# Two attention layers over 64 graphs: the attention of the last eight graphs turned by TensorE, and one output product moved forward

## The chip, the cores and the metric

The kernel runs on one core of one Trainium2 chip. The metric is the device time of one execution in microseconds. Of the kernel before there are three timed runs and one profiled execution.

## The reference

There are 64 graphs of 128 nodes, each node with a row of 384 float32 values, and an adjacency matrix of 128 x 128 for each graph. Two layers of attention with 12 heads of 32 follow one another:

```python
h = jnp.maximum(_layernorm(x), 0.0)
x = x + layer0(h, adj)      # q, k, v projections with bias; scores/sqrt(32) + beta*adj,
                            # masked where adj is 0; softmax; probs @ v
h = jnp.maximum(_layernorm(x), 0.0)
x = x + layer1(h, adj)      # scores/sqrt(384) + 2*adj; softmax; probs @ v; @ Wo.T + bo
```

Graphs do not mix. Only the second layer has an output product (`@ Wo.T`), and for it the attention, whose rows are nodes, must be turned so that its columns lie on the partitions.

## The kernel before

**Passes and steps.** A pass `k` is one graph in one layer: passes 0 to 63 are the first layer, 64 to 127 the second. In the text "graph 127" is pass 127, the last one. All engines run the same loop over steps `t`, from -4 to 137, each with its own list of what it does in a step, and each pass moves through the stages at fixed distances: scores at step `k+4` (`SCORE`), exponentials and the high part of the probabilities at `k+5` (`EXP`), the low part at `k+6` (`LOW`), the product of probabilities and values at `k+7` (`ATTEND`), division and split of the attention at `k+8` (`LATE`), output product and residual at `k+9` (`OUT`), store at `k+10` (`STORE`). Semaphores tie the engines together; there is no planner, and the order on each engine is that in which its `step` function lists the calls.

**Precision.** Values are held as a float16 high part plus a float16 low part (`hi` is a rounded copy, `lo` the difference), and each product is three float16 matmuls (high x high, high x low, low x high). So everything that is turned is turned twice, once for each part.

**From step 128 on** no projections are left. TensorE then does in each step the scores of `t-4` (L1018, up to step 131), `attend(t-7)` (L1035: 36 small matmuls into the bank `ps_o`) and `project_out(t-9)` (L1064: a bias row and nine matmuls into the bank `ps_qk`). VectorE does `reciprocals`, `guard` and `normalise` of `t-8` (L775 to L801), then the twelve heads of `scores_and_tops` of `t-4` (L751), `attn_low(t-8)` (L812) and `finish(t-9)` (L822, which frees `ps_qk`). ScalarE does `exp_last` and `exp_first` of `t-5` (L572, L579), `attn_high(t-8)` (L602), `high_last` and `high_first` of `t-5` (L587, L593). GpSimd does `scaled_tops` and `shift` of `t-5` (L418, L411), `low_last` and `low_first` of `t-6` (L430, L424).

**The queue of SyncE.** It issues every DMA, in program order, and an issue that waits holds up all behind it. In a drain step these are `store(t-10)` (L277, 192 KB), `turn_probs(t-6, low)` (L289), `turn_attn(t-8)` (L300) and `turn_probs(t-5, high)` (L289). A `turn_probs` is a transposing DMA of 128 x 1536 float16 values, `turn_attn` one of 128 x 768 (high and low part of the attention of one graph). There are two buffers of turned probabilities: `high_last` of a graph waits until both transposes of the graph two before have landed (L586), and each transpose waits until the attend of the graph two before has ended.

**The attention of graphs 120 to 127** is written by `normalise` to the bank `ps_turn`, since that bank, in which TensorE turns the rows of the normalised input in earlier steps (`turn_rows`, L1053, from the buffer `h_rows`), is not needed any more. ScalarE copies the high part from there to `attn16`, VectorE subtracts to get the low part, and the DMA turns both into `attnT`, on which `project_out` waits.

Of the kernel before, what the change touches and what calls it, by code (L numbers as in the profile page):

```python
# [8 lines left out]
ALU = mybir.AluOpType  # L9
ACT = mybir.ActivationFunctionType  # L10
# [6 lines left out]
D = HEADS * HD  # L17
KT = D // P
GRAPHS = 64
PASSES = 2 * GRAPHS  # L20
# [14 lines left out]

LOAD, STAT, ROOT, TURN, SPLIT = 11, 9, 6, 5, 4
SCORE, EXP, LOW, ATTEND, LATE, OUT, STORE = 4, 5, 6, 7, 8, 9, 10
ON_VECTOR, ROWED_O = GRAPHS + 8, PASSES - 12
W_Q, W_K, W_V, W_O = range(4)
FETCHED = [2, 0, 1, 5, 3, 4, 6]  # L40
DMA = 16
# [5 lines left out]
def layer_of(k):  # L47

    return k // GRAPHS if 0 <= k < PASSES else None


def two_layers(nc, x, adj, weights, q_bias, k_bias, v_bias, beta, v1_bias, o_bias, out):
# [5 lines left out]
    with ExitStack() as ctx:  # L58
        def sb(name, shape, dt=F32):
            return ctx.enter_context(nc.sbuf_tensor(name, shape, dt))  # L60

        def sem(name):
            return ctx.enter_context(nc.semaphore(name))

        def bank(name):
            return ctx.enter_context(nc.psum_tensor(name, [P, 512], F32))
# [20 lines left out]
        h_rows = sb("h_rows", [P, 2, D])  # L87
# [12 lines left out]
        attnT = sb("attnT", [P, 2, 2, KT, P], F16)  # L100
# [7 lines left out]
        ps_turn = bank("ps_turn")  # L108
# [61 lines left out]
        s_y = sem("s_y")  # L170
        s_sum = sem("s_sum")
        s_attn = sem("s_attn")
        s_attn_hi = sem("s_attn_hi")
        s_attn_lo = sem("s_attn_lo")
        s_attnT = [sem("s_attnT0"), sem("s_attnT1")]
        s_xo = sem("s_xo")
        s_last = sem("s_last")
# [13 lines left out]
        def on_vector(k):  # L191

            return k < ON_VECTOR
# [4 lines left out]

        def attn_of(k):

            if k + LATE >= PASSES:
                return heads(ps_turn[:, 0:D])
            return heads(ps_o[:, 0:HEADS * VW])[:, :, 0:HD]

        def turned(k):
# [11 lines left out]
        def heads(rows):  # L217
            return rows.rearrange("p (h d) -> p h d", h=HEADS)

        def tiles(rows):  # L220
            return rows.rearrange("p (t k) -> p t k", t=KT)
# [12 lines left out]
        def _(sp):  # L234
# [57 lines left out]
            def turn_attn(k):  # L292

                sp.wait_ge(s_attn_lo, k + 1 - GRAPHS)
                sp.nop(nofuse=True)
                if layer_of(k - 2) == 1:

                    sp.wait_ge(s_last, k - 1 - GRAPHS)
                    sp.nop(nofuse=True)
                sp.dma_start_transpose(attnT[:, k % 2].rearrange("p a t q -> p (a t) q"),  # L300
                                       attn16[:, k % 2].rearrange("p a d -> p (a d)")).then_inc(s_attnT[k % 2], DMA)
# [27 lines left out]
            def step(t):  # L329
                if t + LOAD >= 3 * BG and layer_of(t + LOAD) is not None:  # L330
                    load_rows(t + LOAD)
                if t % BG == 0 and BG <= t and layer_of(t + BG) is not None:
                    load_adj(t // BG + 1)
                if layer_of(t - OUT) == 0:
                    store(t - OUT)
                if layer_of(t - STORE) == 1:
                    store(t - STORE)
                if layer_of(t - LATE) == 1 and layer_of(t) == 1:
                    turn_attn(t - LATE)
                if layer_of(t - LOW) is not None:  # L340
                    turn_probs(t - LOW, 1, s_lo_first, s_lo_last)
                if layer_of(t - LATE) == 1 and layer_of(t) is None:
                    turn_attn(t - LATE)
                if layer_of(t - EXP) is not None:
                    turn_probs(t - EXP, 0, s_hi_first, s_hi_last)

# [169 lines left out]
        def _(act):  # L516
# [78 lines left out]

            def attn_high(k):

                act.wait_ge(s_attn, k + 1 - GRAPHS)
                if layer_of(k - 2) == 1:

                    act.wait_ge(s_attnT[k % 2], DMA * ((k - GRAPHS) // 2))
                nc.scalar.activation(heads(attn16[:, k % 2, 0, :]), attn_of(k), ACT.Copy).then_inc(s_attn_hi, 1)  # L602
# [65 lines left out]
        def _(dve):  # L668
# [123 lines left out]
            def normalise(k):  # L792

                sums, r = heads(ps_o[:, 0:HEADS * VW])[:, :, 0:HD], recip[:, :].unsqueeze(2).to_broadcast([P, HEADS, HD])
                if layer_of(k) == 1:

                    dve.wait_ge(s_keep, k - GRAPHS + 1)
                    if layer_of(k - 1) == 1:

                        dve.wait_ge(s_attn_lo, k - GRAPHS)  # L800
                    nc.vector.tensor_tensor(attn_of(k), sums, r, ALU.mult).then_inc(s_attn, 1)  # L801
                else:
                    dve.wait_ge(s_recip, k + 1)
                    if k >= RING:

                        dve.wait_ge(s_store[k % RING], DMA * (k // RING))
                    nc.vector.tensor_tensor(heads(y[:, k % RING, :]), sums, r, ALU.mult).then_inc(s_y, 1)

            def attn_low(k):

                dve.wait_ge(s_attn_hi, k - GRAPHS + 1)
                nc.vector.tensor_tensor(heads(attn16[:, k % 2, 1, :]), attn_of(k), heads(attn16[:, k % 2, 0, :]),  # L812
                                        ALU.subtract).then_inc(s_attn_lo, 1)

# [140 lines left out]
        def _(pe):  # L955
            pe.wait_ge(s_consts, 4)

            def turn(rows, dst):
                for t in range(KT):
                    ins = nc.tensor.transpose(dst[:, P * t:P * (t + 1)], rows[:, P * t:P * (t + 1)], ident[:, :])  # L960
                return ins
# [73 lines left out]
            def attend(k):  # L1035

                pe.wait_ge(s_probsT[k % 2], 2 * DMA * (k // 2 + 1))
                if layer_of(k) == 1 and on_vector(k):
                    pe.wait_ge(s_v_rest, k + 1 - GRAPHS)
                elif layer_of(k) == 1:  # L1040
                    pe.wait_ge(s_v_lo, k + 1 - ON_VECTOR)

                if layer_of(k - 1) == 0:
                    pe.wait_ge(s_y, k)
                elif layer_of(k - 1) == 1:
                    pe.wait_ge(s_attn if k - 1 + LATE >= PASSES else s_attn_lo, k - GRAPHS)
                for h in range(HEADS):
                    for m, (a, b) in enumerate(((0, 0), (0, 1), (1, 0))):
                        ins = nc.tensor.matmul(ps_o[:, VW * h:VW * (h + 1)], probsT[:, k % 2, a, h, :],  # L1049
                                               vals[:, k // BG % 2, k % BG, b, h, :], start=(m == 0), stop=(m == 2))  # L1050
                ins.then_inc(s_o, 1)

            def turn_rows(k):  # L1053
# [7 lines left out]
                    pe.wait_ge(s_hT_lo, k)  # L1061
                turn(h_rows[:, k % 2, :], turned(k)).then_inc(s_hT, 1)

            def project_out(k):  # L1064

                pe.wait_ge(s_attnT[k % 2], DMA * ((k - GRAPHS) // 2 + 1))
                if layer_of(k + OUT) is not None:

                    pe.wait_ge(s_qk_lo, 2 * (k + OUT) + 1)
                else:  # L1070

                    pe.wait_ge(s_out, k - GRAPHS)
                row = bias_rows[:, 1, :] if k >= ROWED_O else None
                split_product(ps_qk[:, 0:D], lambda a, kt: attnT[:, k % 2, a, kt, :],
                              lambda a, kt: weight(1, W_O, a, kt), row).then_inc(s_last, 1)
# [4 lines left out]
            def step(t):  # L1080
                if t < 0:
                    return
                scored = layer_of(t - SCORE) is not None
                if t == 0:

                    pe.wait_ge(s_w_lo, 1)
                    pe.wait_ge(s_rows, 3)
                if t == GRAPHS:

                    pe.wait_ge(s_w_low, len(weights) - 2)  # L1090
                    pe.wait_ge(s_rows, 5)
                if layer_of(t) is not None:
                    project_values(t)
                    project(t, 0)
                if scored and layer_of(t) != 0:
                    score(t - SCORE)
                for g in {2: (4, 5), 3: (6, 7)}.get(t, ()):
                    turn_rows(g)
                if layer_of(t) is not None:
                    project(t, 1)  # L1100
                if scored and layer_of(t) == 0:
                    score(t - SCORE)
                if layer_of(t - ATTEND) is not None:
                    attend(t - ATTEND)
                if layer_of(t - OUT) == 1:
                    project_out(t - OUT)
                for k in {0: (), 1: (), 2: (), 3: (8,)}.get(t, (t + TURN,)):
                    if layer_of(k) is not None:
                        turn_rows(k)

            program(step)


# [24 lines left out]
```

## Time and profile before

| what | value |
|---|---|
| median of three runs | 997.9 us (997.04 to 1000.77) |
| profiled execution, its own time | 997.38 us |
| span of its instructions | 995.7 us |
| TensorE busy, whole span | 940.6 us (94%) |
| VectorE / ScalarE / GpSimd busy | 855.9 / 865.2 / 877.5 us |
| share of the 16 DMA engines, main queue | 92.6% |
| mean granted TensorE clock | 0.985 |

Times in the profile count from the first instruction of the span. "PE" is TensorE, "PEld" its weight loads, DVE is VectorE, ACT ScalarE, POOL GpSimd, SP SyncE, and "SPq" an instruction of SyncE's queue. The granted clock is TensorE's, as a share of 2.4 GHz. The DMA share is the mean busy share of the core's 16 DMA engines and can lie above 1 in a short stretch.

### The profile page before, as it was taken

The page shows a single profiled execution, that of the slowest core. Times are in us where ns is not written, and L with a number is a line of the kernel's source. Part 1 is how long each engine was busy: PE and PEld are TensorE (multiplying, and loading weights), DVE is VectorE, ACT ScalarE, POOL GpSimd, SP SyncE. Part 2 cuts the span into 40 slices and gives each one's busy share as a digit, 9 for nine tenths or more (in the row PEclk, how much of TensorE's full clock was granted, in tenths as well). Part 3 has the DMA queues.
Part 4 walks back from the last instruction along what each step waited for, and adds up shares of the span by engine and source line. Part 5 has one row for each costly group of instructions (what it writes and reads, how often), then busy time and mean ns, then how long its engine had stood idle before and what let it go on. Part 6 is the DMA issues. An engine that isn't in the chain of part 4 may idle for free.

```text
span 995.7 us, 38551 instructions
## 1 busy us (share of the span) xinstructions
PE 940.6 (94%) x13708; PEld 620.5 (62%) x13708; DVE 855.9 (86%) x4438; ACT 865.2 (87%) x1865; POOL 877.5 (88%) x900
## 2 busy tenths in 40 slices
PE   4899999999999999998989999999999999999855
PEld 2566666666666666665656666666666666666532
DVE  5589999999989999989888999889998989988852
ACT  4699999999999999989788888888888888887770
POOL 3679999999999999999899999999999999997780
PEclk9999999999999999999999999999999999999978
DMA  9158999999999999998999999999999999899795
GB/s 299 51 113 176 190 191 200 195 190 196 189 186 184 185 207 186 187 188 158 186 166 184 189 179 185 201 187 175 188 185 191 187 186 182 171 167 162 143 194 114
DMA packets 510598, 179.01 MB, mean 180 GB/s; under 512 B 458308, under 2 KB 510408, under 8 KB 510408
## 3 DMA queue, kind: packets, MB, share of 16 engines
q1 hardware_dynamic: 510408, 176.56, 92.6%
q8 instruction: 109, 1.79, 0.8%
q14 instruction: 81, 0.66, 0.2%
HBM read 38.09 MB, written 25.17 MB: 64 GB/s over the span
## 4 chain that ended last, share of the span: by engine, by line
PE 67%; POOL 12%; DMA 7%; SPq 4%; DVE 4%; issue 3%; ACT 3%; DVEq 0%; POOLq 0%; ACTq 0%
PE ps_qk L969 26%; PE ps_v L969 23%; PE ps_o L1049 8%; DMA probsT<-probs 6%; PE ps_s L1031 5%; POOL probs L430 3%; POOL probs L424 3%; PE ps_turn L960 3%; POOL scores L411 3%; SPq L289 2%; DVE scores L751 2%; POOL rstd L400 1%; POOL y L436 1%; SPq L300 1%; ACT scores L572 1%
## 5 line engine op out<-in xcount | busy, mean ns | idle before, releaser
L751 DVE CUSTOM_DVE_ANT_0 scores<-ps_s,bias 128x128 f32<-128x128 f32 x1536 | 340.4, 284 | 0.1
L969 PE MATMUL ps_qk<-hT,w 128*128 128x512 f16 x1152 | 269.5, 379 | 0.5 <-DVE qk L726 0.5
L572 ACT ACTIVATE scores<-scores,log_top 128x128 f32<-128x128 f32 x768 | 237.4, 392 | 5.5 <-POOL log_top L418 4.5
L430 POOL TENSOR_TENSOR probs<-scores,probs 128x768 f16<-128x768 f32 x128 | 210.6, 1645 | 10.2 <-ACT probs L587 5.2
L424 POOL TENSOR_TENSOR probs<-scores,probs 128x768 f16<-128x768 f32 x128 | 211.4, 1652 | 5.1
L969 PE MATMUL ps_v<-w,hT 128*128 128x384 f16 x1152 | 212.9, 331 | 0.7 <-issue 0.7
L411 POOL TENSOR_TENSOR scores<-scores,top 128x768 f32<-128x768 f32 x128 | 188.2, 1470 | 10.9 <-DVE top L751 10.3
L969 PEld LDWEIGHTS ps_qk<-hT,w 128*128 128x128 f16 x1152 | 112.8, 98 | 123.4 <-DVE qk L726 0.8
L1049 PE MATMUL ps_o<-vals,probsT 128*128 128x33 f16 x4608 | 137.0, 178 | 25.6 <-DMA probsT<-probs 19.6
L969 PEld LDWEIGHTS ps_v<-w,hT 128*128 128x128 f16 x1152 | 114.3, 99 | 68.2 <-issue 5.8
L1049 PEld LDWEIGHTS ps_o<-vals,probsT 128*128 128x128 f16 x4608 | 129.3, 96 | 37.2 <-DMA probsT<-probs 25.5
L969 PE MATMUL ps_v<-hT,w 128*128 128x256 f16 x1116 | 143.0, 273 | 0.0
L751 DVE DVE_READ_ACCUMULATOR2_ANT top<- 128x1 f32 x1536 | 127.3, 83 | 0.0
L579 ACT ACTIVATE scores<-scores,log_scale 128x768 f32<-128x768 f32 x128 | 118.9, 929 | 5.3 <-POOL scores L411 5.3
L969 PEld LDWEIGHTS ps_v<-hT,w 128*128 128x128 f16 x1116 | 102.3, 98 | 33.9 <-DVE vals L709 9.0
L587 ACT ACTIVATE probs<-scores 128x768 f16<-128x768 f32 x128 | 107.4, 839 | 4.7 <-DMA probsT<-probs 2.6
L969 PE MATMUL ps_qk<-w,attnT 128*128 128x384 f16 x576 | 109.9, 338 | 0.0
L593 ACT ACTIVATE probs<-scores 128x768 f16<-128x768 f32 x128 | 106.2, 830 | 0.0
L1031 PEld LDWEIGHTS ps_s<-qk 32*128 32x128 f16 x4608 | 65.4, 93 | 45.1 <-issue 44.5
L530 ACT ACTIVATE h_rows<-xin,neg_mean,rstd 128x384 f32<-128x384 f32 x128 | 89.1, 699 | 4.4 <-POOL neg_mean L404 4.4
L1031 PE MATMUL ps_s<-qk 32*128 32x128 f16 x4608 | 87.2, 215 | 3.9 <-DVE top L751 3.9
L969 PEld LDWEIGHTS ps_qk<-w,attnT 128*128 128x128 f16 x576 | 54.0, 100 | 33.7 <-issue 5.8
(82 smaller groups left out, 1357.8 us busy)
## 6 DMA issues: line engine op xcount, KB each, us to landing
xin<-in_x_dram SPq DMA_DIRECT2D x64, 192.0 KB, 3.2
x<-y SPq DMA_DIRECT2D x64, 192.0 KB, 3.6
xin<-x SPq DMA_DIRECT2D x64, 192.0 KB, 3.1
out_dram<-y SPq DMA_DIRECT2D x64, 192.0 KB, 3.7
adj_in<-in_adj_dram SPq DMA_DIRECT2D x32, 256.0 KB, 3.6
probsT<-probs SPq DMA_TRANSPOSE x256
scores<-in_L_gnn_Wv_dram SPq DMA_DIRECT2D x2, 576.0 KB, 6.5
scores<-in_L_gnn_Wq_dram SPq DMA_DIRECT2D x2, 576.0 KB, 6.4
```

What stands on the lines that cost most here:

```text
L411: nc.gpsimd.tensor_tensor(t, t, top[:, k % (2 * RING), 0:SHIFTED].unsqueeze(2).to_broadcast([P, SHIFTED, P]), ALU.subtract).then_inc(s_shi ...
L424: nc.gpsimd.tensor_tensor(probs[:, k % 2, 1, 0:SHIFTED], scores[:, k % RING, 0:SHIFTED], probs[:, k % 2, 0, 0:SHIFTED], ALU.subtract).then ...
L430: nc.gpsimd.tensor_tensor(probs[:, k % 2, 1, SHIFTED:HEADS], scores[:, k % RING, SHIFTED:HEADS], probs[:, k % 2, 0, SHIFTED:HEADS], ALU.su ...
L530: nc.scalar.activation(h_rows[:, k % 2, :], rows_of(k), ACT.Identity, bias=neg_mean[:, b, r:r + 1], scale=rstd[:, b, r:r + 1]).then_inc(s_ ...
L572: ins = nc.scalar.activation(t, t, ACT.Exp, bias=log_top[:, k % RING, j:j + 1])
L579: nc.scalar.activation(t, t, ACT.Exp, bias=log_scale[:, 0:1]).then_inc(s_exp_first, 1)
L587: nc.scalar.activation(probs[:, k % 2, 0, SHIFTED:HEADS], scores[:, k % RING, SHIFTED:HEADS, :], ACT.Copy) \
L593: nc.scalar.activation(probs[:, k % 2, 0, 0:SHIFTED], scores[:, k % RING, 0:SHIFTED, :], ACT.Copy) \
L751: ins = nc.vector.tensor_tensor_reduce(scores[:, k % RING, h, :], ps_s[:, j, P * u:P * (u + 1)], bias[:, k // BG % 2, k % BG, :], SCALES[l ...
L969: ins = nc.tensor.matmul(dst, stationary(a, t), moving(b, t), start=(row is None and t == 0 and n == 0), stop=(t == KT - 1 and n == 2))
L1031: ins = nc.tensor.matmul(ps_s[:, j, P * u:P * (u + 1)], qk16[rows, b, 0, a, u, tokens], qk16[rows, b, 1, c, u, tokens], start=(n == 0), st ...
L1049: ins = nc.tensor.matmul(ps_o[:, VW * h:VW * (h + 1)], probsT[:, k % 2, a, h, :], vals[:, k // BG % 2, k % BG, b, h, :], start=(m == 0), s ...
```

## The change

For graphs 120 to 127 (`DRAINED` = 120 and up):

- `normalise` writes the attention to `h_rows`, in SBUF, instead of to `ps_turn`.
- TensorE turns it, three float32 transposes of 128 x 128 into `ps_turn` (`turn_attn` of TensorE, new), after it has waited for `normalise`, and for the low part of the graph before to be read out of `ps_turn`.
- `attn_high` and `attn_low` read the turned attention from `ps_turn` and write `attnT` directly. SyncE's `turn_attn` is gone for these graphs, and `project_out` waits for `attn_low` instead of for a DMA.
- TensorE's order in the steps from 128 on was scores, attend, output product. It becomes scores, turn, output product, attend. In step 134 the output product of graph 126 stands ahead of the attend of 127; before it was in step 135.

```diff
+DRAINED = PASSES - LATE
         def attn_of(k):
-            if k + LATE >= PASSES:
-                return heads(ps_turn[:, 0:D])
+            if k >= DRAINED:
+                return heads(h_rows[:, k % 2, :])
...
                     turn_probs(t - LOW, 1, s_lo_first, s_lo_last)
-                if layer_of(t - LATE) == 1 and layer_of(t) is None:
-                    turn_attn(t - LATE)
...
             def attn_high(k):
+                if k >= DRAINED:
+                    act.wait_ge(s_attn_turn, k + 1 - DRAINED)
+                    act.wait_ge(s_last, k - 1 - GRAPHS)
+                    nc.scalar.activation(attnT[:, k % 2, 0], tiles(ps_turn[:, 0:D]), ACT.Copy).then_inc(s_attn_hi, 1)
+                    return
...
             def normalise(k):
+                    if k >= DRAINED + 2:
+                        dve.wait_ge(s_attn_turn, k - 1 - DRAINED)
...
             def attn_low(k):
                 dve.wait_ge(s_attn_hi, k - GRAPHS + 1)
+                if k >= DRAINED:
+                    nc.vector.tensor_tensor(attnT[:, k % 2, 1], tiles(ps_turn[:, 0:D]), attnT[:, k % 2, 0],
+                                            ALU.subtract).then_inc(s_attn_lo, 1)
+                    return
...
             def attend(k):
-                    pe.wait_ge(s_attn if k - 1 + LATE >= PASSES else s_attn_lo, k - GRAPHS)
+                    pe.wait_ge(s_attn if k > DRAINED else s_attn_lo, k - GRAPHS)
...
+            def turn_attn(k):
+                pe.wait_ge(s_attn, k + 1 - GRAPHS)
+                if k > DRAINED:
+                    pe.wait_ge(s_attn_lo, k - GRAPHS)
+                turn(h_rows[:, k % 2, :], ps_turn).then_inc(s_attn_turn, 1)
...
             def project_out(k):
-                pe.wait_ge(s_attnT[k % 2], DMA * ((k - GRAPHS) // 2 + 1))
+                if k >= DRAINED:
+                    pe.wait_ge(s_attn_lo, k + 1 - GRAPHS)
+                else:
+                    pe.wait_ge(s_attnT[k % 2], DMA * ((k - GRAPHS) // 2 + 1))
...
-                if layer_of(t - ATTEND) is not None:
-                    attend(t - ATTEND)
-                if layer_of(t - OUT) == 1:
-                    project_out(t - OUT)
+                if layer_of(t) is not None:
+                    if layer_of(t - ATTEND) is not None:
+                        attend(t - ATTEND)
+                    if layer_of(t - OUT) == 1:
+                        project_out(t - OUT)
+                else:
+                    if layer_of(t - LATE) == 1:
+                        turn_attn(t - LATE)
+                    if layer_of(t - OUT) == 1 and t - OUT != PASSES - 2:
+                        project_out(t - OUT)
+                    if t - ATTEND == PASSES - 1:
+                        project_out(PASSES - 2)
+                    if layer_of(t - ATTEND) is not None:
+                        attend(t - ATTEND)
```

## Rows read from the trace of the kernel before

**Rows 1.** Busy time by stretch: window, length, engines (instructions), clock, DMA share, GB/s

```profile
944.00:983.00 39.00, 22.00 (x345) 13.49 (x346) 19.32 (x105) 19.32 (x42) 23.66 (x20) 0.78 1.00 178
905.00:943.00 38.00, 35.45 (x541) 22.97 (x540) 31.43 (x187) 31.19 (x70) 28.54 (x29) 1.00 0.90 158
```

**Rows 2.** DMA issues from 944 to 983 us: count, KB each, median us to landing

```profile
out_dram<-y SPq DMA_DIRECT2D x6, 192.0 KB, 3.5
probsT<-probs SPq DMA_TRANSPOSE x11
attnT<-attn SPq DMA_TRANSPOSE x7, 3.0
```

**Rows 3.** Busy time by stretch, short stretches

```profile
988.00:990.00 2.00, 0.37 (x2) 0.21 (x3) 0.00 (x0) 0.00 (x0) 0.00 (x0) 0.98 0.80 196
994.00:995.00 1.00, 0.00 (x0) 0.00 (x0) 0.00 (x0) 0.00 (x0) 0.00 (x0) 1.00 0.54 197
949.00:954.00 5.00, 4.54 (x82) 2.76 (x82) 0.86 (x4) 4.12 (x9) 4.84 (x5) 0.66 1.14 196
```

**Rows 4.** SyncE in order of time: start, duration, line, what

```profile
944.29 1.43 SPq L289 DMA_TRANSPOSE probsT<-probs  x1
```

**Rows 5.** GpSimd in order of time; in brackets the idle time before

```profile
945.04 0.20 POOL L418 TENSOR_SCALAR log_top<-top 128x6 f32<-128x6 f32 x1
...
950.08 0.20 POOL L418 TENSOR_SCALAR log_top<-top 128x6 f32<-128x6 f32 x1
...
956.16 0.20 POOL L418 TENSOR_SCALAR log_top<-top 128x6 f32<-128x6 f32 x1 [1.14 <-DVE top L751]
...
971.04 1.64 POOL L424 TENSOR_TENSOR probs<-scores,probs 128x768 f16<-128x768 f32 x1
```

**Rows 6.** The chain of waits that ended last: start, duration, engine and line

```profile
974.77 5.04 DMA probsT<-probs
...
979.85 1.21 PE ps_o L1049 x36
...
984.40 0.14 DVE recip L779
...
985.00 0.58 DVE ps_turn L801
...
986.82 2.76 DMA attnT<-attn
...
989.63 0.34 PE ps_qk L966
989.96 2.82 PE ps_qk L969 x9
...
992.88 0.56 DVE y L822
```

**Rows 7.** TensorE in order of time; in brackets the idle time before

```profile
948.93 1.21 PE L1049 MATMUL ps_o<-vals,probsT 128*128 128x33 f16 x36 [5.33 <-DMA probsT<-probs]
...
974.28 1.06 PE L1049 MATMUL ps_o<-vals,probsT 128*128 128x33 f16 x36 [1.98 <-DVE ps_turn L801]
975.19 0.32 PE L966 MATMUL ps_qk<-bias_rows,ones 128*128 128x384 f16 x1
975.35 1.62 PE L969 MATMUL ps_qk<-w,attnT 128*128 128x384 f16 x9
```

**Rows 8.** Turns of the rows: in order of time, and in the chain of waits

```profile
10.33 1.51 PE L960 MATMUL ps_s<-ident,h_rows 128*128 128x128 f32 x6 [10.33 <-ACT h_rows L530]
...
898.70 0.49 PE L960 MATMUL ps_turn<-ident,h_rows 128*128 128x128 f32 x3
...
898.87 0.33 PE ps_turn L960 x3
```

**Rows 9.** VectorE in order of time

```profile
944.25 0.57 DVE L801 TENSOR_TENSOR ps_turn<-ps_o,recip 128x384 f32<-128x384 f32 x1
```

**Rows 10.** Groups by line: count, busy us, mean ns, idle before

```profile
L602 ACT ACTIVATE attn<-ps_turn 128x384 f16<-128x384 f32 x8 | 3.9, 483 | 18.0 <-DVE ps_turn L801 18.0
```

More of the change, by code:

```diff
@@ L172, in two_layers @@
         s_attn = sem("s_attn")
+        s_attn_turn = sem("s_attn_turn")
         s_attn_hi = sem("s_attn_hi")
```

## The prediction

> **What bounds the kernel now.** I read four views in this order: busy shares by stretch, the DMA issues of the same stretch, the order of time engine by engine, and the chain of waits over the last 20 us. The change touches only graphs 120 to 127 of the second layer, whose attention is finished from step 128 on, when no projections are left. I call steps 128 to 137 the drain; it begins near 939 us.
>
> Up to 943 us TensorE is busy 35.45 of 38 us, and it sets the pace. From 944 to 983 us it is busy 22 of 39 us while the 16 DMA engines have a share of 1.00 [rows 1]. In those 39 us SyncE issued 11 transposes of probabilities (p), 7 of attention (a) and 6 stores (s) [rows 2]. A store alone costs 0.54 us of all engines (994 to 995 us); one attention transpose and one store together cost 2 x 0.80 = 1.6 us (988 to 990 us), so a = 1.07 [rows 3]. The 39.0 us then give p = (39.0 - 7 x 1.07 - 6 x 0.54)/11 = 2.57; taking p = 2a instead gives a = 1.23, p = 2.47. So the middle of the drain is paced by DMA: SyncE's queue goes from transpose to transpose without a break, and the low transpose of graph 127, whose operand GpSimd had ready at 971.04 + 1.64 = 972.7, is issued only at 974.77 and landed at 979.81 [rows 5, 6]. The attend of 127 starts there, at 979.85. From then on the chain is serial: attend, output product of 125, finish, normalise, ScalarE's high part, VectorE's low part, the attention transpose (2.76 us), output product, finish, store, 15.85 us up to 995.7 [rows 6].
>
> **What the change removes.** Eight attention transposes leave SyncE's queue. Five of them (120 to 124) stood ahead of the last probability transpose. The way from first data (944.29 + 1.2 = 945.5) to 979.8 was 34.3 us; less 5 x (1.07 to 1.23) it is 28.1 to 28.9, so by DMA work alone the last one lands at 973.6 to 974.4.
>
> The next thing late is GpSimd. Its drain step (scaled tops, shift, two low parts) repeats in 950.08 - 945.04 = 5.04 us when nothing holds it; from 956.16 it was held, first by 1.14 us for VectorE's tops [rows 5]. The step of 128 is the same as before, because the product of 119 and the attend of 121 find their operands ready. Unheld from there, the low parts of 123, 124, 125, 126 end at 950.0, 955.0, 960.05, 965.1; those of 127 need no shift beside them but wait for ScalarE's high parts, which wait for the landing of 125 at 964.8: they end at 968.8. With issue 0.15 after and 4.6 to land (the low transpose of 122 was issued at 944.29 and its attend began at 948.93 [rows 4, 7]), 126 lands at 969.85 and 127 at 973.6. I call the start of the attend of 126 U: 969.85 by GpSimd, and up to 970.4 if I lay nine p (2.52 each) and four s one behind another from 945.5. I take U = 970.1. Before, U was 974.28 [rows 7]: 4.2 us gained, with bounds 3.9 and 4.4 (and 4.9, if a transpose lands in 4.1 us, now that none of the attention follows close behind it).
>
> **What it adds.** Eight turns of three transposes. The trace has this very form for the rows: 0.49 us for three, 0.33 in the chain of waits [rows 8]. The longest stretch of them, at the program's start, is six in 1.51 us, so three are 0.75 by it, and 1.5 is my upper bound. I take 0.49, because the ones at 898 us read the same rows and write the same bank. VectorE's multiply (0.57 us [rows 9]) now ends in SBUF rows, and ScalarE's and VectorE's split read the same bank as before and write tiles instead of rows: the shapes are the same, so I take 0, with 0.1 us each way as bounds.
>
> The added wait is on TensorE: the turn of k waits for its normalise, and the output product of k-1 and the attend of k+1 stand behind it. The attend needed that normalise before too, to have its bank free. What is new is that product and turn lie in the loop attend, normalise, turn, product, attend: 0.05 + 0.33 + 1.64 (product, until the next may start) + 1.06 + 0.05 + 1.18 = 4.3 us [rows 6 to 8], under GpSimd's 5.04, so hidden; where TensorE runs at its lower clock it is not (second rival). ScalarE waits one turn longer in front of its high parts, and has (19.32 - 2 x 0.48)/4 = 4.6 us of work in a step (four whole steps and two copies more lie in 944 to 983 us [rows 1, 10]): hidden, but by 0.4 us only.
>
> **The end, from U.** Times after U, with TensorE at full clock. Attend 1.06, wait 0.05, normalise chain 1.18: 2.3. Turn: 2.85. Product of 125 starts at 2.7, ends at 4.45 (0.16 + 1.62 with its bias row [rows 7]); finish of 125 at 5.05. Only then is the bank free for the product of 126, the one moved forward: 5.1 to 6.9. The attend of 127 stands behind it: 6.75 to 7.8, at 976.85, and no longer behind its transpose (973.6 to 974.4). Normalised 9.05, turned 9.6, high part 10.1, low part 10.7, finish of 126 at 11.2. Product of 127: to 13.0 at full clock, to 14.4 at half (0.34 + 2.82 = 3.16, the price of the last one before [rows 6]). Finish 0.65, store and end 2.26: 15.9 or 17.3. The granted clock was 0.66 over 949 to 954 us, after TensorE had been idle for 5.33 us [rows 3, 7]; in the tail it has only its 0.5 us of turns to do in the 3.5 us ahead of the last product, which is a shorter idle stretch, so I take the mean, 16.6.
>
> The move taken by itself: without it the attend of 127 would start at 974.5, 2.4 us earlier, and the product and finish of 126 would come into the tail and cost 0.7 us there. So the move costs 1.7 us of the gain, for the reason that it is placed ahead of an attend whose operands now come early. Bounds: +2.4 if TensorE idles in the tail anyway, -0.7 if the last transpose lands late.
>
> **Sum.** End at 970.1 + 16.6 = 986.7 against 995.7: -9.0 us. Of it 4.2 lie before U, 4.8 behind (21.4 became 16.6). The profiled execution took 997.38; the median of the three runs is 997.9, 0.5 above. 997.38 - 9.0 + 0.5 = **988.9 us**.
>
> **The skill against the rows.** Over the drain an attention transpose costs 1.07 to 1.23 us of DMA for 0.197 MB, where the store of as many bytes costs 0.54 [rows 2, 3]. The Trainium skill, page "Advanced Engine Details and Errata", section "X-Bar Transpose (TRN2)", says that transposing DMAs are as fast as ordinary ones. The trace does not agree. By the rule, five transposes would give back 2.7 us, not 5.8; U would be 971.6 and the end 988.2, so 990.4 us.
>
> **Rivals.**
> *The pace of the drain stays.* The DMA engines' time may lie in stalls and in queueing that fewer transposes don't remove (the slice 949 to 954 us shows a share of 1.14 [rows 3]), or ScalarE, with 0.4 us of cover, takes over at the old pace. Then U stays 974.28 and only the tail gains: 974.28 + 16.6 = 990.9, -4.8, or **993.1 us**. Against it: SyncE issued back to back and GpSimd was held.
>
> *TensorE's loop at half clock.* If TensorE, waiting for GpSimd, falls to 1.2 GHz for the whole drain, the loop is 0.05 + 0.75 + 3.2 + 1.21 + 0.05 + 1.2 = 6.5 us, with turns of 1.5 us 7.25. It starts from the end of the normalise of 121 at 944.25 + 0.57 = 944.82 [rows 9]. Five rounds bring that of 126 to 977.3 or 981.1. Behind it the tail at this price: turn 0.8, product 3.2, finish 0.6, product 3.25, attend 1.25, normalise 1.2, turn 0.8, high 0.5, low 0.6, finish 0.5, product 3.25, finish 0.65, end 2.26 = 18.9, or 20.4 with the long turns. The end is 996.2 or 1001.5: slower by 0.5 to 5.8, about **1001.1 us**. It decides from a loop of 6.4 us on. For it: the drain before had a mean granted clock of 0.78 [rows 1]. Against it: in the changed drain the longest wait of TensorE is about 1.3 us a step, against 5.33 before.
> The Trainium skill, page "TensorE: Matmul & The Clock Gate", section "Part 4: PE-mode transpose", says that transposes don't count as busy for that gate; by the rule the turns don't help to hold the clock, which speaks for this rival, and at 0.33 us of 5 it is little.
>
> *The move costs nothing, or all comes sooner.* If the transpose of 127 lands as late as the product of 126 ends, all stands as in the sum, and the end is the same; if U comes at 969.4, its lowest bound, with full clock to the end, it is 985.3, **987.5 us**.
>
> **Chances.** Forecast (987.5 to 991) 0.62; pace stays, whole or in part (991 to 994) 0.24; still faster 0.10; half clock 0.04. The range is 986.5 to 994: at its top the case in which only the tail gains. A change under 0.5% (5 us) can't be told from none. Faster by more, that is under 992.9: 0.62 + 0.10 + half of the second case = 0.85; within 0.5%: 0.12; slower: 0.03.
>
> **What would show it.** Right: no attention transpose in SyncE's queue from 944 us; low parts on GpSimd 5.0 us apart up to 965; the attend of 126 near 970; the attend of 127 released by the product of 126, not by DMA; about 10 us from its start to the end. Wrong: attends still waiting for DMA with a share of 1.0; clock under 0.8 over 950 to 975 us; turns over 1 us; ScalarE's high parts late, so that GpSimd waits for them.

## The result, and the profile after

The changed kernel took 992.87 us in the median of ten runs (989.81 to 996.64), the kernel before, beside it, 997.85 (996.72 to 1000.9). The ratio is 0.9957, 95% interval [0.9942, 0.9972]: 4.3 us faster (2.8 to 5.8), where 9.0 were forecast. The profiled execution took 991.44 us with a span of 989.7. The prediction was wrong in size: the median lies in its range (986.5 to 994), but the forecast of 988.9 lies under every one of the ten runs, and half the gain is missing.

The page of the changed kernel, first its head and then the last part of the chain that ended last (start, duration, engine and line; in the changed file L982 is the product of before's L969, L979 its bias row, L1062 the attend, L973 a turn, L835 finish):

```profile
span 989.7 us, 38582 instructions
PE 942.7 (95%) x13732; PEld 624.0 (63%) x13732; DVE 856.1 (86%) x4438; ACT 865.4 (87%) x1865; POOL 878.0 (89%) x900
```

```profile
965.58 2.38 PE ps_qk L982 x9
967.96 0.91 PE ps_o L1062 x36
...
970.91 1.46 PE ps_qk L982 x9
972.38 0.91 PE ps_o L1062 x36
...
975.32 1.48 PE ps_qk L982 x9
...
976.89 0.57 DVE y L835
...
977.92 1.46 PE ps_qk L982 x9
979.38 0.91 PE ps_o L1062 x36
...
981.62 0.56 PE ps_turn L973 x3
...
984.22 2.60 PE ps_qk L982 x9
```

In this profile most steps are as forecast. The attention transposes are gone from the end of the chain [rows 6]. The last attend, at 979.22, is released by the product of 126 (977.92 to 979.38) and not by a landing. The products of 125 and 126, ahead of it, cost 1.48 and 1.46 us, that of 127, at half clock, 2.60. Two things are not as forecast. The attend of 126, at 972.21, was released by the product of 124 and not by a landing. And the product of 123 ran at half clock too (2.38), after the attend of 124 had waited 0.77 us for a landing. GpSimd ran without a hold:

```profile
947.64 0.20 POOL L418 TENSOR_SCALAR log_top<-top 128x6 f32<-128x6 f32 x1
...
952.69 0.20 POOL L418 TENSOR_SCALAR log_top<-top 128x6 f32<-128x6 f32 x1
...
957.73 0.20 POOL L418 TENSOR_SCALAR log_top<-top 128x6 f32<-128x6 f32 x1
...
962.77 0.20 POOL L418 TENSOR_SCALAR log_top<-top 128x6 f32<-128x6 f32 x1
```

That is GpSimd in order of time: 5.04 us a step, three times, where before the third row came 6.1 us after the second [rows 5].

To compare, I count from the start of the drain, the first `log_top` row that has 3.4 us of idle time before it (939.15 in the trace before, 941.76 here). By that count the drain went from 56.55 to 47.94 us, 8.6 less, nearly the 9.0 of the sum. But the way up to it was 2.6 us longer, and the timed gain is half. So either the part ahead of the drain had grown, or this one profile showed the drain at its best.

### The profile page after: what moved, and what is told of

It is laid out like the page before. It is cut to its first block, busy times and chain, and to the rows that moved or that the text cites. A ratio compares the mean times of both kernels' runs of the same rounds, so it can differ in the third digit from the quotient of the medians.

```text
span 989.7 us, 38582 instructions
## 1 busy us (share of the span) xinstructions
PE 942.7 (95%) x13732; PEld 624.0 (63%) x13732; DVE 856.1 (86%) x4438; ACT 865.4 (87%) x1865; POOL 878.0 (89%) x900
## 4 chain that ended last, share of the span: by engine, by line
PE 70%; POOL 11%; DMA 6%; issue 4%; ACT 3%; DVE 3%; SPq 2%; DVEq 0%; POOLq 0%; ACTq 0%
PE ps_qk L982 27%; PE ps_v L982 24%; PE ps_o L1062 9%; DMA probsT<-probs 6%; PE ps_s L1044 6%; PE ps_turn L973 3%; POOL probs L424 3%; POOL probs L430 3%; POOL scores L411 3%; SPq L291 1%; DVE scores L757 1%; ACT scores L572 1%; PE ps_v L979 1%; POOL rstd L400 1%; POOL y L436 1%
## 5 line engine op out<-in xcount | busy, mean ns | idle before, releaser
L982 PE MATMUL ps_qk<-hT,w 128*128 128x512 f16 x1152 | 270.2, 380 | 0.3 <-DVE qk L732 0.3
L982 PE MATMUL ps_v<-w,hT 128*128 128x384 f16 x1152 | 213.0, 331 | 0.6 <-issue 0.6
L982 PEld LDWEIGHTS ps_qk<-hT,w 128*128 128x128 f16 x1152 | 112.9, 98 | 123.7 <-issue 1.5
L982 PEld LDWEIGHTS ps_v<-w,hT 128*128 128x128 f16 x1152 | 114.1, 99 | 68.3 <-issue 5.6
L1062 PE MATMUL ps_o<-vals,probsT 128*128 128x33 f16 x4608 | 137.0, 178 | 12.1 <-DMA probsT<-probs 12.0
L1062 PEld LDWEIGHTS ps_o<-vals,probsT 128*128 128x128 f16 x4608 | 129.6, 96 | 23.4 <-DMA probsT<-probs 16.3
L982 PE MATMUL ps_v<-hT,w 128*128 128x256 f16 x1116 | 142.9, 273 | 0.0
L982 PEld LDWEIGHTS ps_v<-hT,w 128*128 128x128 f16 x1116 | 102.4, 98 | 33.6 <-DVE vals L715 8.0
L982 PE MATMUL ps_qk<-w,attnT 128*128 128x384 f16 x576 | 107.4, 333 | 0.0
L973 PE MATMUL ps_turn<-ident,h_rows 128*128 128x128 f32 x384 | 67.3, 285 | 12.1 <-DVE h_rows L810 8.1
```

What stands on the lines that cost most here:

```text
L982: ins = nc.tensor.matmul(dst, stationary(a, t), moving(b, t), start=(row is None and t == 0 and n == 0), stop=(t == KT - 1 and n == 2))
```

## The experiments

Three theories stood against one another. A: the part ahead of the drain scatters. B: the new build slows it. C: the drain itself scatters, through the clock of TensorE.

**The changed kernel again**, with no edit.

> The changed kernel once more, unchanged. The sum of the prediction was made for the drain, and in the two profiles the drain (from GpSimd's scaled tops of graph 123, the row with 3.4 us of idle time before it, to the end) went from 56.55 us (939.15 to 995.7) to 47.94 us (941.76 to 989.7), -8.6, while the 939 us ahead of it were 2.6 us longer. Theory A (the part ahead of the drain scatters from execution to execution, and the ten timed runs caught more of it): this profile shows a drain of 47.5 to 49 us again, and a start of the drain anywhere from 938 to 943 us; ratio 0.990 to 0.997. Theory C (the drain itself scatters, by the clock of TensorE and by landings): the start of the drain stays within 1 us of 941.8 and the drain is between 48 and 54 us.

Measured: 993.35 us, ratio 0.9951 [0.9928, 0.9974]. The drain began at 938.25 and took 53.15 us. The chain of waits over its end:

```profile
964.40 5.47 DMA probsT<-probs
...
969.92 1.12 PE ps_o L1062 x36
...
972.37 0.90 PE ps_turn L973 x3
973.27 0.32 PE ps_qk L979
973.59 2.90 PE ps_qk L982 x9
...
976.58 0.57 DVE y L835
...
977.28 0.48 PE ps_qk L979
977.76 2.88 PE ps_qk L982 x9
980.64 0.96 PE ps_o L1062 x36
...
982.92 0.56 PE ps_turn L973 x3
...
985.20 0.48 PE ps_qk L979
985.67 2.90 PE ps_qk L982 x9
```

All three last products are in the chain and cost 2.9 us each; in the first profile the first two cost 1.46. That, the bias rows (0.48 for 0.32) and the first turn (0.90 for 0.55) make 21.5 us from the attend of 126 to the end, as much as before the change (21.4), in place of 17.5. What TensorE did before its clock fell, in order of time, with the idle time in brackets:

```profile
969.92 1.11 PE L1062 MATMUL ps_o<-vals,probsT 128*128 128x33 f16 x36 [1.78 <-DMA probsT<-probs]
972.37 0.90 PE L973 MATMUL ps_turn<-ident,h_rows 128*128 128x128 f32 x3 [1.34 <-DVE h_rows L810]
```

It waited 1.78 us for the landing of 126, did the attend, and waited 1.34 for its normalise. In the first profile the attend of 126 did not wait for a landing, and the turn behind it cost 0.55. So theory C holds for the length of the drain, though not for its start, which it had within 1 us of 941.8. A holds beside it for the start, which moved from 941.8 to 938.3 with the same kernel. The first profile was the second fastest of its ten timed runs (991.44 us); this one (993.16) lies near the median of its twelve.

**One unused semaphore in the kernel before.**

```diff
+        s_attn_turn = sem("s_attn_turn")
```

> The kernel before with one more semaphore declared, at the place where the change declares it, and never used; nothing else differs, so every later semaphore has another number. Theory B (the new build, by its numbering of semaphores or its placement, makes the part ahead of the drain slower): drain starts 2 to 4 us later than 939.15 and the ratio is 1.002 to 1.004. Theory A: ratio 0.999 to 1.001 over the rounds, the drain is 56.5 us, and its start lies anywhere from 938 to 942 us.

Measured: 997.96 us, ratio 0.9993 [0.9972, 1.0014]; the drain 55.9 us, its start at 945.10, later than I had allowed. The profiled execution was the slowest of the twelve (1002.68 us). Theory B falls by the ratio, as far as it lay in the semaphore, and the start of the drain scatters by 6 us with a kernel that does the same. In the changed kernels it lay between 937.5 and 941.8.

**The product of 126 back in step 135.**

```diff
-                    if layer_of(t - OUT) == 1 and t - OUT != PASSES - 2:
+                    if layer_of(t - OUT) == 1:
                         project_out(t - OUT)
-                    if t - ATTEND == PASSES - 1:
-                        project_out(PASSES - 2)
```

> The changed kernel with the output product of graph 126 back in step 135, behind the turn of 127; the attend of 127 then stands behind the product of 125. By my sum the attend of 127 starts 2.4 us earlier relative to that of 126 (or when its transpose lands, about 4.2 us after the start of the attend of 126), and the tail behind it is 0.7 us longer: 1.0 to 1.7 us less than the changed kernel's drain, 46.2 to 47 us, ratio to before 0.2% lower than that of the changed kernel. Rival (the move is right, since the product of 126 and its finish fill time in which TensorE waits): the drain is 0.5 to 1 us longer than the changed kernel's.

Measured: 988.22 us, ratio 0.9898 [0.9869, 0.9927]. The direction is as expected, the size is not: 0.53% under the changed kernel measured beside it, and not 0.2%. The drain is 47.6 us, 0.6 over what was expected, since the product of 125 ran at half clock. The wait for the landing of 126 is as long as in the changed kernel (1.81 us), but the clock came back sooner. The second profile of this kernel, taken for the table further down, shows the same, the attends and products from 126 on in order of time:

```profile
969.88 1.07 PE L1062 MATMUL ps_o<-vals,probsT 128*128 128x33 f16 x36 [1.58 <-DMA probsT<-probs]
...
972.84 3.05 PE L982 MATMUL ps_qk<-w,attnT 128*128 128x384 f16 x9
975.67 1.16 PE L1062 MATMUL ps_o<-vals,probsT 128*128 128x33 f16 x36
...
978.72 1.63 PE L982 MATMUL ps_qk<-w,attnT 128*128 128x384 f16 x9
...
981.32 1.62 PE L982 MATMUL ps_qk<-w,attnT 128*128 128x384 f16 x9
```

Here the attend of 127 follows the slow product at once, and the granted clock is 1.00 again from 977 us on. With the product moved TensorE waits 0.81 us for the bank in that place, the product of 126 still runs at half clock, and then that of 127 too.

**The product of 126 behind the attend of 127.** The changed kernel with the product directly behind that attend, and on VectorE `finish(126)` ahead of `attn_low(127)`.

```diff
+                    if t - OUT == PASSES - 2:
+                        finish(t - OUT)
                     if late == 1:
                         attn_low(t - LATE)
-                    if layer_of(t - OUT) == 1:
+                    if layer_of(t - OUT) == 1 and t - OUT != PASSES - 2:
                         finish(t - OUT)
...
+                    if layer_of(t - ATTEND) is not None:
+                        attend(t - ATTEND)
                     if t - ATTEND == PASSES - 1:
                         project_out(PASSES - 2)
-                    if layer_of(t - ATTEND) is not None:
-                        attend(t - ATTEND)
```

> The changed kernel with the output product of graph 126 directly behind the attend of 127 and ahead of the turn of 127, and the finish of 126 ahead of the low part of 127 on VectorE, so that the bank is free sooner. By my sum: the attend of 127 starts with the landing of its transpose, 4.2 to 4.6 us after the attend of 126 began instead of 7.0; the product of 126 runs while VectorE normalises; the last product starts right behind the low part of 127. Drain 44.0 to 45.5 us against 47.9, ratio 0.3% under that of the changed kernel. Rival: TensorE is not what the tail waits for, and it is the same as the changed kernel within 0.5 us.

Measured: 988.33 us, ratio 0.989 [0.9857, 0.9922], drain 47.24 us, 1.7 over what was expected. The ratio is 0.61% under that of the changed kernel, where 0.3% was expected, so the rival falls. Its products of 125 and 126 cost 2.88 and 1.81 us in the chain, so that the attend of 127 began 6.3 us after that of 126, and not 4.2 to 4.6. It can't be told from the kernel with the product back.

**TensorE's waits filled.** If the clock is what scatters, work in the waits must hold it up. The matmuls write a bank that nothing reads.

```diff
+            def fill(n):
+                for _ in range(n):
+                    nc.tensor.matmul(ps_v[:, 0:D], weight(1, W_O, 0, 0)[:, 0:P], weight(1, W_O, 0, 1), start=True, stop=True)
...
+                        if t - ATTEND == PASSES - 2:
+                            fill(5)
                         attend(t - ATTEND)
+                        if t >= PASSES + 3:
+                            fill(6)
```

and `fill(8)` ahead of the last product: 37 matmuls in all. In the changed order:

> The changed kernel, with TensorE given work to do where it waits in the last steps: after each attend from step 131 on six matmuls of 128x384 into a bank that nothing reads any more, five ahead of the attend of 126, eight ahead of the last output product; their results are used by nobody. In the two profiles of the changed kernel the drain took 47.9 and 53.15 us; in the second one the products of 125, 126 and 127 cost 2.9 us each in the chain of waits, and not 1.46, and all three are in the chain. Theory C (the clock of TensorE falls in its waits, and the chain pays for it, by chance of when): the granted clock stays near 1.0, the products are 1.5 us each, the drain is 45.5 to 47.5 us, the timed median is 3 to 5 us under the changed kernel's 993 and the runs lie closer together. Rival (late landings make both): the clock may stay high, but the median is 992 to 995 us.

With the product back:

> The same filling with the output product of 126 back in step 135. It tells how much of the 4.8 us between the changed kernel (993) and the one with the product back (988.2) is clock, and how much is the order itself, for which my sum had 1.0 to 1.7 us. Theory C: with the filling it gains 0 to 2 us only on the one without (986 to 988), so that the two orders, both filled, differ by 1 to 2 us. Rival (the order costs 4 to 5 us whatever the clock does): 983 to 984.

With the product behind the attend:

> The filling with the product of 126 directly behind the attend of 127 and the finish of 126 ahead of the low part of 127 (five matmuls ahead of the last product, none directly behind the attend of 127). Theory C: drain 44 to 45.5 us, median 984.5 to 986.5. Rival: as without filling, 988.

With the product back nothing is laid in ahead of the last product, so these are 29 matmuls and not quite the same filling. With the product behind the attend there are 28.

Measured side by side: 989.95 us, ratio 0.9926 [0.9906, 0.9947]; 986.66 us, 0.9902 [0.9882, 0.9922]; 986.81 us, 0.9891 [0.9869, 0.9912]. The drains are 48.0, 46.1 and 45.0 us. The filled changed kernel is 0.25% under the unfilled one measured before, and its six runs span 5 us, where twelve had spanned 11; its drain is 0.5 us over the expectation. The 986.81 lies 0.3 us over the expected range. The two orders, filled, differ by 0.24%, 2.4 us, a little over the 1 to 2 us expected, and not by the 0.53% they differ by without.

**Only graphs 126 and 127 turned by TensorE**, orders as before, the DMA for 120 to 125.

```diff
+def by_pe(k):
+    return 126 <= k < 128
```

(with `by_pe(k)` where the change has `k >= DRAINED`, and the attend ahead of the product.)

> The kernel before with only graphs 126 and 127 turned by TensorE, all orders as before (attend, then output product; the transposing DMA for 120 to 125). It keeps the pace of the drain and takes the serial transpose of 127 away. By my sum: attend of 127 at 40.5 to 41 us after the start of the drain as before, the tail 13.3 to 14.5 us instead of 15.85, ratio 0.9975 to 0.999. If most of the gain of the change lay in the tail and not in the pace (the second rival of the prediction turned round), the ratio would be 0.995.

Measured: 994.92 us, ratio 0.9987 [0.997, 1.0003]; drain 52.45 us, attend of 127 at 40.2 us, tail from there 12.3 us, 1.0 less than expected. The ratio lies in the expected range and excludes 0.995, but its interval takes in 1: the gain can't be told from none, and the profiled execution was the fastest of the twelve (991.59 us). Up to the attend of 126 its drain does what the kernel before does, and it took 33.8 us for that, where the profile of before had taken 35.1.

**The four cells on one chip.** Changed kernel, changed and filled, product back, product back and filled.

> The 2 x 2 of clock and order on one chip, first cell: the changed kernel as it is. Theory C (half of what the move costs, and most of what the sum missed, is TensorE at half clock in the last three output products): ratio 0.994 to 0.997; in the profile at least one, at most all three of the products of 125, 126, 127 take about 2.9 us; drain between 48 and 53.5 us. Rival (the earlier differences were the scatter of the timing between calls): no cell differs from another by more than 0.15%.

> Second cell: the changed kernel with TensorE's waits filled from step 131 on. Theory C: 0.2 to 0.4% under the first cell (0.991 to 0.9935), products 1.5 us each, drain 47.5 to 48.5 us, attend of 126 at 31.7 us after the start of the drain, tail from there 16.3 us. Rival: as the first cell.

> Third cell: product of 126 back in step 135, not filled. Theory C: 0.3 to 0.55% under the first cell (0.989 to 0.991). Rival: as the first cell within 0.15%.

> Fourth cell: product of 126 back in step 135, filled. Theory C: the order alone is then worth 0.15 to 0.25% (the second cell minus this one; 1.9 us in the profiles), and the filling 0 to 0.1% (third minus this one): 0.989 to 0.991; drain 46 to 46.5 us.

| | not filled | filled |
|---|---|---|
| product moved | 993.25 us, 0.995 [0.9929, 0.9972] | 989.97 us, 0.9915 [0.9885, 0.9946] |
| product back | 987.43 us, 0.9906 [0.9873, 0.994] | 987.54 us, 0.9906 [0.9874, 0.9938] |

Filling gives 0.35% in the moved order and nothing in the other. The move costs 0.44% without filling and 0.09% with it. So the first three cells came out as expected; in the fourth the order alone is worth less than the 0.15 to 0.25% expected, and the drain is 45.4 us and not 46 to 46.5. The intervals of neighbouring ratios overlap, since all four share the scatter of the kernel before. The times of two cells compared directly do better: in the moved order the mean of the seven filled runs lies 3.4 us under that of the twelve unfilled ones, with a 95% interval of 1.4 to 5.5. The same comparison of the two filled orders gives 1.0 us here and 2.4 us in the runs before, give or take some 2.3 us each, so the cost of the order alone rests mainly on the profiles. The last products of the unfilled changed kernel and of the filled one, in order of time, each from the turn of 126 on:

```profile
972.67 0.90 PE L973 MATMUL ps_turn<-ident,h_rows 128*128 128x128 f32 x3 [1.34 <-DVE h_rows L810]
...
973.68 3.09 PE L982 MATMUL ps_qk<-w,attnT 128*128 128x384 f16 x9
...
977.86 3.08 PE L982 MATMUL ps_qk<-w,attnT 128*128 128x384 f16 x9
...
985.81 2.89 PE L982 MATMUL ps_qk<-w,attnT 128*128 128x384 f16 x9
```

```profile
974.35 0.55 PE L974 MATMUL ps_turn<-ident,h_rows 128*128 128x128 f32 x3 [0.36 <-DVE h_rows L811]
...
974.90 1.63 PE L983 MATMUL ps_qk<-w,attnT 128*128 128x384 f16 x9
...
977.50 1.62 PE L983 MATMUL ps_qk<-w,attnT 128*128 128x384 f16 x9
...
983.79 1.62 PE L983 MATMUL ps_qk<-w,attnT 128*128 128x384 f16 x9
```

And the stretch 965 to 985 us, by busy time (PE, PEld, DVE, ACT, POOL), granted clock, DMA share and GB/s, of the first profile of the changed kernel, of the last unfilled one, and of the last filled one:

```profile
965.00:985.00 20.00, 13.45 (x165) 8.72 (x162) 7.65 (x20) 4.57 (x9) 5.96 (x4) 0.93 0.69 137
```

```profile
965.00:985.00 20.00, 12.24 (x111) 7.08 (x111) 6.17 (x19) 2.02 (x4) 3.12 (x2) 0.74 0.51 91
```

```profile
965.00:985.00 20.00, 16.88 (x192) 10.44 (x191) 7.65 (x20) 3.35 (x6) 4.49 (x3) 1.00 0.63 130
```

The granted clock is 0.93, 0.74 and 1.00; the drains are 47.9, 53.2 and 48.0 us. The filling did not change the landings: the landing of 126 took 5.71 us in the unfilled profile and 5.47 in the filled one, and the attend of 126 began 31.9 and 31.7 us after the start of the drain.

## Why the prediction was wrong

Split at the attend of 126 (U in the prediction), the profiles say where the gain lies. From the start of the drain to U, and from U to the end, in us:

| kernel | to U | from U |
|---|---|---|
| before; before with the semaphore; tail only (to U alone) | 35.1, 33.9, 33.8 | 21.4, 22.0 |
| changed, three profiles | 30.5, 31.7, 31.9 | 17.5, 21.5, 21.3 |
| changed, filled, two | 31.7, 31.7 | 16.3, 16.4 |
| product back, two | 31.7, 31.5 | 16.0, 15.9 |
| product back, filled, two | 31.7, 30.6 | 14.4, 14.8 |
| product behind the attend; the same filled | 31.4, 31.7 | 15.9, 13.4 |

- **The tail's term is the one that failed most.** The sum had 16.6 us from U, a mean of 15.9 at full clock and 17.3 with the last product at half. Measured were 17.5, 21.5 and 21.3: in two profiles of three, the turn of 126 and the products of 125, 126 and 127 all ran at half clock. The prediction gave half clock one product, and otherwise only the whole drain at once, a rival at 0.04. Against that rival it set that TensorE's longest wait would be about 1.3 us a step. Ahead of the attend of 126 it waited 1.78 and 1.76 us, for a landing, and this is the case between, which the prediction missed: in the second profile the granted clock is 1.00 in 969 to 970 us, 0.83 in the next and 0.50 in 971 to 972, so it falls in the attend behind that wait, and the serial tail pays. With the waits filled the tail is 16.3 and 16.4: the 15.9 of the sum and some 0.4 us, most of it because the attend of 127 began 7.0 us after that of 126 and not 6.75.
- **The pace's term was too large.** The sum gained 4.2 us up to U, from one profile of before. That one was at the slow end: 34.3 is the mean of the three that keep the old pace. The eleven others have a mean of 31.4, so the pace is worth 2.9 us. With U forecast 30.95 us after the start, 31.7 was the usual value. GpSimd was on time, with its low part of 126 done 25.97 us after the start in the second profile where 25.95 were forecast; the landing, put at 4.6 us, took 5.47.
- **What made the old pace is not separated.** In the trace before, the attend of 126 was not released by a landing but by the normalise of 125 [rows 7]. VectorE had that one behind the finish of 123, and so behind a product at half clock:

```profile
969.33 2.98 PE L969 MATMUL ps_qk<-w,attnT 128*128 128x384 f16 x9
```

```profile
972.41 0.56 DVE L822 SCALAR_TENSOR_TENSOR y<-ps_qk,xin 128x384 f32<-128x384 f32 x1 [3.19 <-PE ps_qk L969]
...
973.57 0.57 DVE L801 TENSOR_TENSOR ps_turn<-ps_o,recip 128x384 f32<-128x384 f32 x1
```

The new order takes that product out of the way as well. No run took the transposes away and kept the order, so how much of the 2.9 us each gives is not shown.

- **Together** 2.9 from the pace and 21.7 - 20.1 = 1.6 from the tail are 4.5 us, against 4.3 timed. Of the 9.0 forecast 1.3 are missing in the pace and 3.2 in the tail. Filled, 2.9 and 5.4 are 8.3, against 7.4 and 8.5 timed (0.9926, 0.9915).
- **The first rival's number, not its mechanism.** "The pace of the drain stays" was priced at 993.1, and 992.87 was measured. But the pace did change, and it was the tail, which that rival had let gain 4.8 us, that gave back most of it.
- **The move.** The prediction put its cost at 1.7 us with the reason that holds: the attend of 127 stands behind two products though its operand has landed. The filled profiles show 1.9 and 1.6 us from U (16.3 and 14.4; 16.4 and 14.8), the filled ratios 2.4 and 0.9 us. Unfilled it cost 5.3 and 4.4 us by the ratios, since with the product back only the product of 125 ran at half clock, and with it moved all three. The clock's share of it was not in the sum.
- **What held.** In the trace before, the chain to the attend of 127 runs through SyncE's queue from 950.17 to 979.80 us without a break. After the change GpSimd's 5.04 us a step followed, the attend of 127 was released by the product, turns cost 0.55 us at full clock. ScalarE's cover nearly sufficed: GpSimd waited at most 0.16, 0.29 and 0.55 us for it in the three profiles of the changed kernel, each time with the low parts of 127.
- **The chances.** By its ratio (0.43%) the gain lies in the case "within 0.5%", which had 0.12; by its median, 992.87, it lies at the very edge of "under 992.9", which had 0.85 (its three terms add up to 0.84). That the median is in the range owes more to the range's width than to the sum.
- **The rule on transposing DMAs.** The Trainium skill, page "Advanced Engine Details and Errata", section "X-Bar Transpose (TRN2)", says that transposing DMAs are as fast as ordinary ones. By that rule the prediction's sum was 990.4 us, nearer to the 992.87 measured than its 988.9. That does not speak for the rule: the rows that the prediction held against it stand, no run here separates it further, and the missing 4.7 us are those above.
- **The rule on the clock.** In the changed kernel the clock fell to half in the attend behind the wait of 1.78 us, ahead of the turn. The Trainium skill, page "TensorE: Matmul & The Clock Gate", section "Part 4: PE-mode transpose", says that transposes don't count as busy for the gate. The runs can't show that, as none filled a wait with transposes.

What stays open: why the part ahead of the drain scatters by over 7 us between executions (starts at 937.5 to 945.1 us in fourteen profiles). The change doesn't touch it, and the ratio of the semaphore run excludes only that one more semaphore makes it. Open too is why the landing of 126 took 5.2 to 5.7 us in most profiles, and not 4.6.

The best versions are the product back or behind the attend of 127. By the ratios they are 0.9 to 1.1% faster than the kernel before, twice what the change brings and more, and among themselves they can't be told apart.

## What to carry to other kernels

Where an engine-bound loop runs dry, the end is a chain of single operations, and each matmul group in it has two prices, 1.46 and 2.9 us here. Price such a tail at both, and look at the wait ahead of it, after which the clock may be the lower one: a mean over one operation is not enough. A product that is moved ahead of the operation on the critical path is free only as long as that operation's operand is late; when the same change makes the operand early, move it back. And where the gain is a hundredth of the kernel, one profile of before is one draw: the same code took 33.8 to 35.1 us for the stretch that the sum was made from.

## What the runs showed of the hardware

The granted clock of TensorE in 965 to 985 us was 0.93 in one profile of the changed kernel, and 0.73 and 0.74 in two others with the same program. In those two it had waited 1.78 and 1.76 us for a transposing DMA ahead of the attend of 126, in the first one not. With the product back the same wait (1.81 and 1.58 us) was followed by one product at half clock and not by three, and the clock over the same stretch was 0.91. 37 matmuls of 0.16 us that nobody reads, laid into the waits, held it at 1.00 there and made the changed kernel 0.25 to 0.35% faster. A transposing DMA of 128x1536 values landed 3.8 to 5.7 us after its issue in the chains of these profiles.
